# A graph layer on one core: a bias made one step later, marks made once, and the last scalings on two engines

## The chip, the cores and the metric

One core of a Trainium2 chip runs the kernel. The metric is the device time of one execution in microseconds (us): 685.59 us before the change, the median of three runs (685.36 to 687.82 us).

## The reference

The input is a graph of 50,000 nodes with 256 features each (`x`, float32) and 25,000 edges, sorted by target node `dst`, with a source node `src` and 128 edge features each. One attention layer with one head is computed, added to `x` with a relu, and normalised over the features:

```python
h = x @ Wn.T + bn
e = edge_attr @ We.T + be
a = leaky_relu(sum((h[src] + e) * attn, axis=-1), 0.01)    # one score per edge
m = segment_max(a, dst); a = exp(a - m[dst])
a = a / (segment_sum(a, dst)[dst] + 1e-16)                 # softmax per target node
out = segment_sum(h[src] * a[:, None], dst)
x = layernorm(x + relu(out))                               # over 256 features, eps 1e-5
```

The projection is linear, so the kernel sums weighted rows of `x` per target node first and projects the sums.

## The kernel before, in words

**Two tilings.** The nodes stand in 391 tiles of 128 (the last has 80). The edges stand in 313 spans: span g holds all edges whose target lies in 160 consecutive nodes, up to 128 edges, one per partition. `need(t)` is the last span that tile t needs, 0.8 spans a tile.

**Setup** (up to about 90 us). VectorE and TensorE reduce the edge features to one term per edge, in 39 loads. VectorE also works out where each span's edges begin; GpSimd gathers each span's window of source and target indices; `dr` holds the targets relative to the span's first node, with one row for each span (108 partitions, 3 spans each). `dr` goes through DRAM (`dwin_dram`) into `dwin`, laid out by batch. The edge terms go through DRAM too, into `cwin`; the first batch's softmax waits for them at z (L1308).

**Softmax in batches.** The spans are treated in 12 batches of 16 to 32, spans on partitions, edges in the free dimension. VectorE runs a chain for each: masks (L1297 marks in `cont` the edges whose left neighbour has the same target, L1300 turns that into the penalty `neg`, 0 or -3e38), z, leaky, a running maximum forward and backward, shifted, after ScalarE's exponential two running sums, denom, reciprocal, alpha. TensorE turns scores (L1012) and alphas (L1018) between layouts. The steps at which these happen come from two tuples of offsets, CALM and BRISK (lines 130 and 131), the first four batches after batch 0 at the brisk pace; `DONE` is the step by which a batch's scores are there.

**The loop** runs over steps t = 0 to 413, written out for every engine; each engine works through its own list in order, and semaphores tie the lists. For tile t:

- GpSimd gathers the rows of `x` for the spans ahead (L723), into a ring of 64, and for a group of 16 tiles takes the power -1/2 of the variances, `rstd` (L752), at step `ROOT_AT`.
- VectorE makes the weight matrix M of a span (L1361), the scores of spans ahead (L1131), adds the projection to the rows of `x` (X, L1403), takes statistics (L1409), and by groups of 16 tiles (the last groups have 4 and 3) sums, square, variance, `var_e` (L1438, step t+n+4), and the bias `nmr` (L1444, step `OFFSET_AT` = t+n+6), which waits for `rstd`.
- TensorE aggregates a span (L1026) and projects a tile (L1036).
- ScalarE evacuates the aggregate (L869), lays the bias of tile t+2 into the projection's bank (seed, L878; it waits for X of tile t-1), and scales tile t-LAG in place, LAG = 23 (apply, L885): `X * rstd + nmr`.
- SP stores groups of four tiles once they are scaled and loads groups ahead into the ring of 40 tiles.

Of the kernel before, what the change touches and what calls it, by code (L numbers as in the profile page):

```python
# [39 lines left out]
P = 128  # L40
# [44 lines left out]
RX = 40  # L85
# [17 lines left out]
WT_AT, DWIN_AT, DWIN_BACK_AT, TURN_AT, SRC_AT, PARTS_AT = 6, 10, 24, 8, 9, 11  # L103
# [32 lines left out]
MASKS = [None] + [max(0, Z[k] - 3) for k in range(1, NB)]  # L136
# [33 lines left out]
OFFSET_AT = [t + n + 6 for t, n in VGROUPS]  # L170
LAG = VAR + 7
LAST_STEP = NT + LAG

# [22 lines left out]
def gnn_kernel(nc, x, src, dst, edge, Wn, bn, We, be, attn, out):  # L196
    with ExitStack() as ctx:
# [16 lines left out]
        dwin_dram = dram("dwin_dram", [TB * TR, P], F32)  # L214
# [78 lines left out]
        dwin = sb("dwin", [BMAX, NB, P])  # L293
        cwin = sb("cwin", [BMAX, NB, P])
        cont = sb("cont", [BMAX, P + 1])
# [43 lines left out]
        rows_f = part_of_X(2, TB * FIRST_COLS).rearrange("p (a b) -> p a b", a=TB)  # L339
        away = part_of_X(6, TB * P).rearrange("p (a b) -> p a b", a=TB)  # L340
# [58 lines left out]
        s_dwin = sem("s_dwin")  # L399
        s_dwin2 = sem("s_dwin2")  # L400
# [28 lines left out]
        s_srcm = sem("s_srcm")  # L429
        s_srcidx = sem("s_srcidx")  # L430
# [112 lines left out]
        DWIN_LOADS = 16 * len(batch_rows(dwin_dram, 0))  # L543
# [15 lines left out]
        def _(sp):  # L559
# [252 lines left out]
        def _(act):  # L812
# [13 lines left out]
            for c in range(NECH):  # L826
# [11 lines left out]
                if c == DWIN_AT:  # L838
# [4 lines left out]
                if c == DWIN_BACK_AT:  # L843
                    act.wait_ge(s_dwin, 16)
                    for at, rows in batch_rows(dwin_dram, 0):
                        act.dma_start(at(dwin), rows).then_inc(s_dwin2, 16)
# [9 lines left out]
                .then_inc(s_ctab0, 16)  # L856

# [30 lines left out]
            with act.If(windows_fit(act)):  # L888
                exponentials(0)
# [6 lines left out]
                for t in range(LAST_STEP):  # L896
                    if t in EXPO:
                        exponentials(EXPO.index(t))
# [4 lines left out]
                    if 0 <= t - LAG < NT:  # L903
# [199 lines left out]
        def _(dve):  # L1103
# [36 lines left out]
            dve.memset(cont[:, 0:1], 0.0).then_inc(dve_step, 1)  # L1140
            dve.memset(cont[:, P:P + 1], 0.0).then_inc(dve_step, 1)
            steps[0] += 5
# [43 lines left out]
            for k in range(TB):  # L1186
# [11 lines left out]
                .then_inc(s_srcm, 1)  # L1198
            edge_terms(range(TURN_AT, SRC_AT))
# [88 lines left out]
            def softmax(k, *parts):  # L1288

                rows, done = slice(0, BATCHES[k]), 10 * k  # L1290
# [324 lines left out]
```

## Time and profile before

| | |
|---|---|
| median of three runs | 685.59 us |
| profiled execution | 685.43 us |
| its span, first to last instruction | 683.7 us |
| TensorE busy | 595.6 us (87%) |
| VectorE busy | 601.7 us (88%) |
| ScalarE busy | 513.5 us (75%) |
| GpSimd busy | 417.2 us (61%) |
| mean DMA rate | 217 GB/s |

Busy time is the union of an engine's instruction records. Records of one engine overlap a little, so what one instruction costs is read from start to start. Records of TensorE are stretched while it waits in its pipeline. Idle time is put down to the instruction behind it, with what ended it.

### The profile page before, as it was taken

Reading aid. Unit: us, or ns where it says so; the run is one execution under the profiler, and the core shown is the slowest. Engines: PE = TensorE matmul, PEld = TensorE weight load, DVE = VectorE, ACT = ScalarE, POOL = GpSimd, SP = SyncE. Lnnn points to the kernel's source line nnn. Section 1 sums busy time; section 2 is a strip of 40 time slices with the busy share of each in tenths; the row PEclk is TensorE's granted clock in tenths of the full one; section 3 lists DMA queues with packets and bytes.
Section 4 is the critical chain, followed back from the end, with each engine's and each line's share of the span. In section 5 each row is a group of like instructions: output and inputs, shape, how many; then the busy total and the mean of one; then the engine's idle time right before and its main releaser. Section 6 shows DMA issues by size and latency. Waiting matters only on the chain.

```text
span 683.7 us, 12321 instructions
## 1 busy us (share of the span) xinstructions
PE 595.6 (87%) x3105; PEld 521.7 (76%) x3105; DVE 601.7 (88%) x2538; ACT 513.5 (75%) x1164; POOL 417.2 (61%) x370
## 2 busy tenths in 40 slices
PE   1699168989989889899899989999999999999990
PEld 1588167979878778788778878887987888899990
DVE  1599389899999999899899999999999999999871
ACT  3542034578879778689789878988888888899997
POOL 4267677777867857767867787785768670111102
PEclk9999999899999999999999999999999999999996
DMA  8977676156777667577778867776886786665646
GB/s 259 375 250 247 149 237 198 49 172 214 245 209 242 204 193 238 173 229 239 222 212 251 247 208 245 236 231 208 253 251 195 232 241 192 188 209 186 202 158 206
DMA packets 137264, 148.61 MB, mean 217 GB/s; under 512 B 13928, under 2 KB 125695, under 8 KB 137194
## 3 DMA queue, kind: packets, MB, share of 16 engines
q1 hardware_dynamic: 117070, 119.09, 55.2%
q0 software_dynamic: 15536, 26.45, 13.7%
q10 hardware_dynamic: 4588, 2.28, 1.2%
q8 instruction: 27, 0.44, 0.3%
q14 instruction: 43, 0.35, 0.1%
HBM read 111.51 MB, written 56.41 MB: 246 GB/s over the span
## 4 chain that ended last, share of the span: by engine, by line
PE 26%; POOL 25%; DVE 24%; issue 17%; DMA 3%; ACT 3%; SPq 2%; POOLq 0%; ACTq 0%; DVEq 0%
POOL G L723 18%; PE R L1036 17%; PE A L1026 9%; POOL rstd L752 6%; DVE junk L1131 4%; DVE stats L1409 4%; DVE X L1403 4%; DVE M L1361 3%; ACT X L885 2%; DVE X L1118 2%; DVE ea_own L1118 1%; SPq L576 1%; DMA dsw<-ds_table,win_i 1%; DMA X<-in_L_gnn_Wn 1%; DMA c_lin<-c_out 1%
## 5 line engine op out<-in xcount | busy, mean ns | idle before, releaser
L1036 PE MATMUL R<-WT,AT 128*128 128x256 f32 x1564 | 412.2, 390 | 15.4 <-ACT AT L869 13.1
L723 POOL DMA_INDIRECT G<-in_x,srcidx x313 | 328.2, 1049 | 103.8 <-issue 86.4
L1036 PEld LDWEIGHTS R<-WT,AT 128*128 128x128 f32 x1564 | 276.7, 192 | 60.1 <-ACT AT L869 31.8
L885 ACT ACTIVATE X<-X,nmr,rstd 128x256 f32<-128x256 f32 x391 | 227.5, 587 | 11.7 <-DVE nmr L1444 11.4
L878 ACT ACTIVATE R<-bn_all,has_col 128x256 f32<-128x256 f32 x391 | 186.9, 479 | 60.7 <-DVE X L1403 56.8
L1026 PE MATMUL A<-M,G 128*128 128x160 f32 x1252 | 225.1, 303 | 0.7 <-DVE M L1361 0.7
L1026 PEld LDWEIGHTS A<-M,G 128*128 128x128 f32 x1252 | 207.5, 193 | 17.5 <-DVE M L1361 0.8
L1403 DVE SCALAR_TENSOR_TENSOR X<-R,X 128x256 f32<-128x256 f32 x391 | 160.3, 410 | 10.7 <-PE R L1036 10.4
L1409 DVE BATCH_NORM_STATS2 stats<-X 128x6 f32<-128x256 f32 x391 | 161.3, 413 | 0.0
L869 ACT COPY AT<-A 128x320 f32<-128x320 f32 x313 | 128.9, 412 | 33.8 <-PE A L1026 27.8
L752 POOL TENSOR_TENSOR rstd<-var_e,power 128x16 f32<-128x16 f32 (+2 forms) x26 | 74.5, 2866 | 130.6 <-DVE var_e L1438 130.4
L1131 DVE CUSTOM_DVE_ANT_0 junk<-G,u_bc 128x256 bf16<-128x256 f32 x313 | 128.3, 414 | 2.3 <-DMA G<-in_x,srcidx 2.3
L1361 DVE TENSOR_SCALAR M<-iota_f,drel,alpha_col 128x160 f32<-128x160 f32 x313 | 111.5, 357 | 0.1
L949 PEld LDWEIGHTS R<-v_col,X 128*128 128x128 f32 x118 | 29.2, 329 | 5.9 <-ACT X L831 5.9
L949 PE MATMUL R<-v_col,X 128*128 128x1 f32 x118 | 27.9, 329 | 1.9 <-ACT X L831 1.9
L1018 PE MATMUL pS<-ident,alpha 32*128 32x32 f32 (+3 forms) x12 | 3.0, 253 | 29.0 <-DVE alpha L1346 29.0
L831 ACT COPY X<-pC 128x256 f32<-128x256 f32 x20 | 7.5, 373 | 27.7 <-PE pC L942 27.7
L1018 PEld LDWEIGHTS pS<-ident,alpha 32*128 32x128 f32 (+3 forms) x12 | 1.7, 145 | 31.9 <-DVE alpha L1346 31.7
L1444 DVE SCALAR_TENSOR_TENSOR nmr<-sums,rstd 128x16 f32<-128x16 f32 (+2 forms) x26 | 4.5, 174 | 24.0 <-POOL rstd L752 24.0
L1131 DVE DVE_READ_ACCUMULATOR2_ANT score<- 128x1 f32 x313 | 24.4, 78 | 0.0
L861 ACT ACTIVATE w<-shifted 32x128 f32<-32x128 f32 (+3 forms) x12 | 3.6, 303 | 20.2 <-DVE shifted L1326 20.1
L1118 DVE CUSTOM_DVE_ANT_0 X<-X,v_bc 128x128 f32<-128x128 f32 x73 | 16.7, 287 | 0.1
(149 smaller groups left out, 283.5 us busy)
## 6 DMA issues: line engine op xcount, KB each, us to landing
X<-in_x SPq DMA_DIRECT2D x97, 512.0 KB, 5.2
out<-X SPq DMA_DIRECT2D x97, 512.0 KB, 3.4
X<-in_edge_attr SPq DMA_DIRECT2D x21, 320.0 KB, 8.1
ea_own<-in_edge_attr SPq DMA_DIRECT2D x18, 320.0 KB, 7.9
G<-in_x,srcidx POOLq DMA_INDIRECT x313, 3.4
ds_table<-in_dst ACTq DMA_DIRECT2D x1, 1552.0 KB
ds_table<-in_src SPq DMA_DIRECT2D x1, 1552.0 KB
c_table<-c_lin SPq DMA_DIRECT2D x1, 1296.0 KB
```

The lines of the kernel that those rows point to most:

```text
L723: pool.indirect_dma_start(G[:, g % RG, :], None, x, bass.IndirectOffsetOnAxis(ap=srcidx[:, g:g + 1], axis=0), bounds_check=N - 1, oob_is_e ...
L752: pool.tensor_tensor(rstd[:, group], var_e[:, group], power[:, 0:n], ALU.pow)\
L869: act.copy(AT[:, :, at:at + SPAN], A[g % 2][:, 0:KC * SPAN].rearrange("p (c n) -> p c n", c=KC))\
L878: act.activation(projected(t), bn_all[:, :], ACT.Copy, scale=has_col[:, t:t + 1])\
L885: act.activation(tile, tile, ACT.Identity, bias=nmr[:, t:t + 1], scale=rstd[:, t:t + 1])\
L949: mm = pe.matmul(pe_terms[:, at:at + 1], turned_edges(c - 1)[:, e * P:(e + 1) * P], v_col[:, :], start=True, stop=True)
L1026: mm = pe.matmul(A[g % 2][:, c * SPAN:(c + 1) * SPAN], G[:, g % RG, c * P:(c + 1) * P], M[:, g % MR, :], start=True, stop=True)
L1036: mm = pe.matmul(projected(t), AT[:, c, at:at + P], WT[:, c, :], start=False, stop=(c == KC - 1), skip_group_check=True)
L1131: dve.tensor_tensor_reduce(out=junk[:, g % JUNK, :], in0=G[:, g % RG, :], in1=u_bc[:, :], scale=1.0, scalar=0.0, op0=ALU.mult, op1=ALU.add ...
L1361: dve.tensor_scalar(M[:, g % MR, :], iota_f[:, :], drel[:, g:g + 1], alpha_col[:, g:g + 1], ALU.is_equal, ALU.mult).then_inc(s_M, 1)
L1403: dve.scalar_tensor_tensor(out=tile, in0=projected(t), scalar=0.0, in1=tile, op0=ALU.max, op1=ALU.add).then_inc(s_y, 1)
L1409: dve.bn_stats(stats[:, t % STATS, :], X[:, t % RX, :]).then_inc(s_stats, 1)
```

## The change

1. `OFFSET_AT` becomes t+n+7 and LAG becomes 24: nmr is asked for one step later, and so are the scaling and the stores.
2. The tuples: alpha's turn comes two steps after alpha in the brisk pace too, the calm pace is a step shorter, and five batches instead of four are brisk.
3. The marks are made once, in setup, for all spans (108 partitions, 3 x 127 comparisons), with zero columns at both ends; they take the way through DRAM that `dr` took. The penalty of a batch is made by ScalarE, `cont * 3e38 - 3e38`, three steps ahead of z. VectorE's running maximum waits for it.
4. In the last 24 tiles, from 367 on, VectorE scales the odd tiles (12) and ScalarE the even ones. Every scaling waits for its group's nmr; before, only the first of each group did. SP waits for both counts.

```diff
-CALM = (2, 3, 4, 5, 6, 7, 8, 9, 10, 11, 12, 13, 15, 16)
-BRISK = (1, 2, 2, 3, 3, 4, 5, 6, 6, 7, 7, 8, 9, 10)
-PACE = [None] + [BRISK] * 4 + [CALM] * (NB - 5)
+CALM = (2, 3, 4, 5, 6, 7, 8, 9, 10, 11, 11, 12, 14, 15)
+BRISK = (1, 2, 2, 3, 3, 4, 5, 6, 6, 7, 7, 8, 10, 11)
+PACE = [None] + [BRISK] * 5 + [CALM] * (NB - 6)
...
-OFFSET_AT = [t + n + 6 for t, n in VGROUPS]
-LAG = VAR + 7
+OFFSET_AT = [t + n + 7 for t, n in VGROUPS]
+LAG = VAR + 8
...
+def applied_by_dve(t):
+    return t >= NT - LAG and t % 2 == 1
...
# SP
-                    sp.wait_ge(s_apply, min(XGROUP * (q + 1), NT))
+                    by_act, by_dve = applied(min(XGROUP * (q + 1), NT) - 1)
+                    sp.wait_ge(s_apply, by_act)
+                    if by_dve:
+                        sp.wait_ge(s_apply_dve, by_dve)
...
# ScalarE
-                    act.wait_ge(s_dr, 1)
-                    act.dma_start(dwin_dram[:, :].rearrange("(k p) e -> p k e", p=TR), dr[0:TR, :, :])\
-                        .then_inc(s_dwin, 16)
+                    act.wait_ge(s_same, 1)
+                    act.dma_start(cont_dram[:, :].rearrange("(k p) e -> p k e", p=TR), cont_w[0:TR, :, :])\
+                        .then_inc(s_cont_w, 16)
...
+            def penalty(k):
+                rows = slice(0, BATCHES[k])
+                if k == 0:
+                    act.wait_ge(s_cont, CONT_LOADS)
+                else:
+                    act.wait_ge(s_shift, k)
+                act.activation(neg[rows, :], cont[rows, k, :], ACT.Identity, bias=minus_big[rows, 0:1],
+                               scale=BIG).then_inc(s_neg, 1)
...
             def apply(t):
-                if (t, VAR) in VGROUPS or t in (VGROUPS[-2][0], VGROUPS[-1][0]):
-                    act.wait_ge(s_offset, [first for first, _ in VGROUPS].index(t) + 1)
+                act.wait_ge(s_offset, group_of(t) + 1)
...
+                    if t in PENALTY_AT:
+                        penalty(PENALTY_AT.index(t))
...
-                    if 0 <= t - LAG < NT:
+                    if 0 <= t - LAG < NT and not applied_by_dve(t - LAG):
                         apply(t - LAG)
...
# VectorE, setup, behind the masked indices (L1197)
+            dve.memset(cont_w[0:TR, :, 0:1], 0.0).then_inc(dve_step, 1)
+            dve.memset(cont_w[0:TR, :, P:P + 1], 0.0).then_inc(dve_step, 1)
+            steps[0] += 2
+            dve.wait_ge(dve_step, steps[0])
+            dve.tensor_tensor(cont_w[0:TR, :, 1:P], dr[0:TR, :, 1:P], dr[0:TR, :, 0:P - 1], ALU.is_equal)\
+                .then_inc(s_same, 1)
...
# VectorE, softmax
-                    if part == "masks":
-                        if k == 0:
-                            dve.wait_ge(s_dwin2, DWIN_LOADS)
-                        else:
-                            dve.wait_ge(s_alpha, k)
-                        dve.tensor_tensor(cont[rows, 1:P], dwin[rows, k, 1:P], dwin[rows, k, 0:P - 1],
-                                          ALU.is_equal).then_inc(s_soft, 1)
-                        dve.wait_ge(s_soft, done + 1)
-                        dve.tensor_scalar(neg[rows, :], cont[rows, :], -1.0, BIG, ALU.add, ALU.mult)\
-                            .then_inc(s_soft, 1)
...
+                        dve.wait_ge(s_neg, k + 1)
...
# VectorE, loop
+            def apply(t):
+                dve.wait_ge(s_offset, group_of(t) + 1)
+                tile = X[:, t % RX, :]
+                dve.tensor_scalar(tile, tile, rstd[:, t:t + 1], nmr[:, t:t + 1], ALU.mult, ALU.add)\
+                    .then_inc(s_apply_dve, 1)
...
                     if t in SQUARE_AT:
                         group_variance(SQUARE_AT.index(t))
+                    if 0 <= t - LAG < NT and applied_by_dve(t - LAG):
+                        apply(t - LAG)
```

## Rows read from the trace of the kernel before

**Rows 1.** Busy us and instructions by stretch; then TensorE clock, DMA share, GB/s

```profile
400.00:560.00 160.00, 154.47 (x822) 134.01 (x822) 154.93 (x612) 138.64 (x316) 116.57 (x100) 1.00 0.75 230
600.00:650.00 50.00, 50.00 (x280) 45.53 (x279) 44.26 (x160) 46.72 (x108) 8.83 (x3) 1.00 0.64 198
```

**Rows 2.** VectorE's nmr, 128 to 600 us: duration, then its idle time

```profile
L1444 DVE SCALAR_TENSOR_TENSOR nmr<-sums,rstd x20: 174/175/177, 132.7 to 585.1; 128x16 f32<-128x16 f32 x20
...
  POOL rstd L752: 18.8, 20
```

**Rows 3.** Groups of 600 to 667 us: count, busy us, mean ns, idle

```profile
L1403 DVE SCALAR_TENSOR_TENSOR X<-R,X 128x256 f32<-128x256 f32 x52 | 21.7, 417 | 7.0 <-PE R L1036 6.7
```

**Rows 4.** The page's costliest groups: count, busy us, mean ns, idle and releaser

```profile
L723 POOL DMA_INDIRECT G<-in_x,srcidx x313 | 328.2, 1049 | 103.8 <-issue 86.4
...
L1018 PE MATMUL pS<-ident,alpha 32*128 32x32 f32 (+3 forms) x12 | 3.0, 253 | 29.0 <-DVE alpha L1346 29.0
```

**Rows 5.** GpSimd's rstd, 125 to 560 us: duration, then its idle time

```profile
L752 POOL TENSOR_TENSOR rstd<-var_e,power x19: 2928/2976/3317, 129.8 to 558.9; 128x16 f32<-128x16 f32 x19
...
  DVE var_e L1438: 38.8, 14
```

**Rows 6.** VectorE in order of time, 443 to 448 us: start, duration, operation, idle

```profile
443.38 0.27 DVE L1438 TENSOR_SCALAR var_e<-var_n 128x16 f32<-128x16 f32 x1
...
445.54 0.27 DVE L1297 TENSOR_TENSOR cont<-dwin 32x127 f32<-32x127 f32 x1
445.85 0.22 DVE L1300 TENSOR_SCALAR neg<-cont 32x129 f32<-32x129 f32 x1
445.99 0.40 DVE L1403 SCALAR_TENSOR_TENSOR X<-R,X 128x256 f32<-128x256 f32 x1
446.98 0.18 DVE L1444 SCALAR_TENSOR_TENSOR nmr<-sums,rstd 128x16 f32<-128x16 f32 x1 [0.58 <-POOL rstd L752]
```

**Rows 7.** GpSimd in order of time, the same stretch

```profile
443.74 3.21 POOL L752 TENSOR_TENSOR rstd<-var_e,power 128x16 f32<-128x16 f32 x1
```

**Rows 8.** GpSimd's rstd in order of time, 129 to 230 us

```profile
129.75 2.94 POOL L752 TENSOR_TENSOR rstd<-var_e,power 128x16 f32<-128x16 f32 x1 [1.59 <-DVE var_e L1438]
...
155.69 3.32 POOL L752 TENSOR_TENSOR rstd<-var_e,power 128x16 f32<-128x16 f32 x1 [2.66 <-DVE var_e L1438]
...
177.69 3.20 POOL L752 TENSOR_TENSOR rstd<-var_e,power 128x16 f32<-128x16 f32 x1
```

**Rows 9.** VectorE's nmr in order of time, 158 to 160 us

```profile
159.04 0.18 DVE L1444 SCALAR_TENSOR_TENSOR nmr<-sums,rstd 128x16 f32<-128x16 f32 x1 [1.22 <-POOL rstd L752]
```

**Rows 10.** VectorE in order of time, three stretches of setup

```profile
2.81 0.06 DVE L1140 MEMSET cont<- 32x1 f32 x1
...
34.57 0.56 DVE L1197 TENSOR_TENSOR X<-X,dsw 108x384 f32<-108x384 f32 x1
35.05 0.28 DVE L1118 CUSTOM_DVE_ANT_0 X<-X,v_bc 128x128 f32<-128x128 f32 x1
...
85.34 0.28 DVE L1308 TENSOR_TENSOR z<-pS,cwin 16x128 f32<-16x128 f32 x1 [9.02 <-DMA cwin<-c_table,win_i]
```

**Rows 11.** Groups of ScalarE, 350 to 560 us

```profile
L878 ACT ACTIVATE R<-bn_all,has_col 128x256 f32<-128x256 f32 x148 | 70.9, 479 | 22.3 <-DVE X L1403 20.0
...
L861 ACT ACTIVATE w<-shifted 32x128 f32<-32x128 f32 x3 | 0.9, 309 | 0.6 <-DVE shifted L1326 0.5
```

**Rows 12.** VectorE in order of time, 286 to 291 us

```profile
287.72 0.42 DVE L1131 CUSTOM_DVE_ANT_0 junk<-G,u_bc 128x256 bf16<-128x256 f32 x1 [2.12 <-DMA G<-in_x,srcidx]
```

**Rows 13.** VectorE and ScalarE in order of time, from 667 us on

```profile
668.57 0.17 DVE L1444 SCALAR_TENSOR_TENSOR nmr<-sums,rstd 128x16 f32<-128x16 f32 x1 [1.00 <-POOL rstd L752]
...
668.78 11.40 ACT L885 ACTIVATE X<-X,nmr,rstd 128x256 f32<-128x256 f32 x23 [1.24 <-DVE nmr L1444]
```

**Rows 14.** Busy us by stretch at the end, columns as in rows 1

```profile
674.00:675.00 1.00, 0.00 (x0) 0.00 (x0) 0.00 (x0) 1.00 (x3) 0.00 (x0) 0.50 1.00 339
672.00:682.00 10.00, 0.00 (x0) 0.00 (x0) 0.16 (x1) 8.19 (x17) 0.77 (x1) 0.50 0.85 285
```

More of the change, by code:

```diff
@@ L135 @@
     [None] + [DONE[k] + PACE[k][i] for k in range(1, NB)] for i in range(14))
-MASKS = [None] + [max(0, Z[k] - 3) for k in range(1, NB)]
+PENALTY_AT = [None] + [max(0, Z[k] - 3) for k in range(1, NB)]
 def scored_to(t):
@@ L169, with group_of, applied @@
 ROOT_AT = [t + n + 4 for t, n in VGROUPS]
-OFFSET_AT = [t + n + 6 for t, n in VGROUPS]
-LAG = VAR + 7
+OFFSET_AT = [t + n + 7 for t, n in VGROUPS]
+LAG = VAR + 8
 LAST_STEP = NT + LAG
+def group_of(t):
+    return next(v for v, (first, n) in enumerate(VGROUPS) if first <= t < first + n)
+def applied_by_dve(t):
+    return t >= NT - LAG and t % 2 == 1
+def applied(t):
+    by_dve = sum(applied_by_dve(i) for i in range(t + 1))
+    return t + 1 - by_dve, by_dve
 def stages(*parts):
@@ L292, in gnn_kernel @@
         part = sb("part", [P, 2, NM * MS], BF16)
[L293 removed]
+        cont = sb("cont", [BMAX, NB, P + 1])
+        minus_big = sb("minus_big", [P, 1])
         cwin = sb("cwin", [BMAX, NB, P])
[L295 removed]
         neg = sb("neg", [BMAX, P + 1])
@@ L398, in gnn_kernel @@
         s_win = sem("s_win")
-        s_dwin = sem("s_dwin")
-        s_dwin2 = sem("s_dwin2")
+        s_cont_w = sem("s_cont_w")
+        s_cont = sem("s_cont")
         s_ea = [sem(f"s_ea{i}") for i in range(ERING)]
@@ L429, in gnn_kernel @@
         s_srcm = sem("s_srcm")
+        s_same = sem("s_same")
+        s_neg = sem("s_neg")
+        s_apply_dve = sem("s_apply_dve")
         s_srcidx = sem("s_srcidx")
@@ L837, in _ @@
                     act.copy(WT[:, :, :], R[0][:, :].rearrange("p (c d) -> p c d", c=KC)).then_inc(s_WT, 1)
-                if c == DWIN_AT:
-                    act.wait_ge(s_dr, 1)
-                    act.dma_start(dwin_dram[:, :].rearrange("(k p) e -> p k e", p=TR), dr[0:TR, :, :])\
-                        .then_inc(s_dwin, 16)
[L843 to L846, printed above, removed]
+                if c == CONT_AT:
+                    act.wait_ge(s_same, 1)
+                    act.dma_start(cont_dram[:, :].rearrange("(k p) e -> p k e", p=TR), cont_w[0:TR, :, :])\
+                        .then_inc(s_cont_w, 16)
+                if c == CONT_BACK_AT:
+                    act.wait_ge(s_cont_w, 16)
+                    for at, rows in batch_rows(cont_dram, 0):
+                        act.dma_start(at(cont), rows).then_inc(s_cont, 16)
             act.wait_ge(s_cready, 1)
@@ L888, in _ @@
             with act.If(windows_fit(act)):
+                penalty(0)
                 exponentials(0)
@@ L1139, in _ @@
             dve.memset(wrong[:, :], 0.0).then_inc(dve_step, 1)
-            dve.memset(cont[:, 0:1], 0.0).then_inc(dve_step, 1)
-            dve.memset(cont[:, P:P + 1], 0.0).then_inc(dve_step, 1)
-            steps[0] += 5
+            dve.memset(minus_big[:, :], -BIG).then_inc(dve_step, 1)
+            steps[0] += 4
             link(dve.tensor_copy(node0[:, :], node0_i[:, :]))
@@ L1288, in softmax @@
             def softmax(k, *parts):
[L1290 removed]
+                rows, done = slice(0, BATCHES[k]), 8 * k
                 for part in parts:
[L1292 to L1301 removed]
                     if part == "z":
@@ L1310, in softmax @@
                     if part == "leaky":
-                        dve.wait_ge(s_soft, done + 3)
+                        dve.wait_ge(s_soft, done + 1)
                         dve.scalar_tensor_tensor(out=a[rows, :], in0=z[rows, :], scalar=SLOPE,
@@ L1315, in softmax @@
                     if part == "runmax":
-                        dve.wait_ge(s_soft, done + 4)
+                        dve.wait_ge(s_soft, done + 2)
+                        dve.wait_ge(s_neg, k + 1)
                         dve.tensor_tensor_scan(runmax[rows, :], neg[rows, 0:P], a[rows, :], -BIG, ALU.add,
@@ L1319, in softmax @@
                     if part == "segmax":
-                        dve.wait_ge(s_soft, done + 5)
+                        dve.wait_ge(s_soft, done + 3)
                         dve.tensor_tensor_scan(backward(segmax[rows, :]), backward(neg[rows, 1:P + 1]),
@@ L1324, in softmax @@
                     if part == "shifted":
-                        dve.wait_ge(s_soft, done + 6)
+                        dve.wait_ge(s_soft, done + 4)
                         dve.tensor_tensor(shifted[rows, :], a[rows, :], segmax[rows, :], ALU.subtract)\
@@ L1329, in softmax @@
                         dve.wait_ge(s_exp, k + 1)
-                        dve.tensor_tensor_scan(runsum[rows, :], cont[rows, 0:P], w[rows, :], 0.0, ALU.mult,
+                        dve.tensor_tensor_scan(runsum[rows, :], cont[rows, k, 0:P], w[rows, :], 0.0, ALU.mult,
                                                ALU.add).then_inc(s_soft, 1)
                     if part == "segsum":
-                        dve.wait_ge(s_soft, done + 7)
-                        dve.tensor_tensor_scan(backward(segsum[rows, :]), backward(cont[rows, 1:P + 1]),
+                        dve.wait_ge(s_soft, done + 5)
+                        dve.tensor_tensor_scan(backward(segsum[rows, :]), backward(cont[rows, k, 1:P + 1]),
                                                backward(runsum[rows, :]), 0.0, ALU.mult, ALU.max)\
@@ L1337, in softmax @@
                     if part == "denom":
-                        dve.wait_ge(s_soft, done + 8)
+                        dve.wait_ge(s_soft, done + 6)
                         dve.tensor_scalar(denom[rows, :], segsum[rows, :], 1e-16, None, ALU.add)\
@@ L1341, in softmax @@
                     if part == "recip":
-                        dve.wait_ge(s_soft, done + 9)
+                        dve.wait_ge(s_soft, done + 7)
                         dve.reciprocal(rdenom[rows, :], denom[rows, :]).then_inc(s_soft, 1)
                     if part == "alpha":
-                        dve.wait_ge(s_soft, done + 10)
+                        dve.wait_ge(s_soft, done + 8)
                         dve.tensor_tensor(alpha[rows, :], w[rows, :], rdenom[rows, :], ALU.mult)\
@@ L1480, in _ @@
                     scores(range(scored_to(t - 1), scored_to(t)))
-                    for steps_of, name in ((MASKS, "masks"), (Z, "z"), (LEAKY, "leaky"), (RUNMAX, "runmax"),
+                    for steps_of, name in ((Z, "z"), (LEAKY, "leaky"), (RUNMAX, "runmax"),
                                            (SEGMAX, "segmax"), (SHIFT, "shifted"), (RUNSUM, "runsum"),
```

10 lines of the change are left out of this document (5 added, 5 removed).

## The prediction

> **What bounds the kernel now.** I read the busy time by stretch first, then who sat idle for whom. Between 400 and 560 us [rows 1] VectorE is busy 154.9 of 160 us, and what it lacks is almost all one wait: nmr, behind GpSimd's rstd [rows 2], 18.8 us in 20 waits up to 600 us, 0.94 each. TensorE shows 154.5 us there, but its records stretch while the engines behind it hold it up, so I count tiles instead: a tile has 7.2 matmul records (4 for the projection, 4 times 0.8 for the aggregation), and 822 records are 114 tiles, 1.40 us a step. From 600 to 650 us, where the scores are done, 280 records are 38.9 tiles, 1.285 us a step, and now VectorE waits for TensorE (7.0 us between 600 and 667 us, [rows 3]). So TensorE's own pace is 1.285 us; up to about 600 us VectorE sets the pace, and every idle or saved microsecond of it there is worth one until the next engine is late. After 600 us nothing saved on VectorE counts.
>
> GpSimd is the next one. A gather costs it 1.05 us and about 0.28 us of issue [rows 4], 1.33 us; a group of 16 steps has 12 to 15 gathers and an rstd of 3.0 to 3.3 us. Of 19 groups it waited in 14 for VectorE's var_e, 38.8 us together [rows 5]; in the other five var_e was already there or came as it finished its last gather.
>
> All sums are made against the profiled execution, 685.43 us (span 683.7 us and 1.7 us around it); the median of the runs shown, 685.59 us, is 0.02% above it, so I take them as one.
>
> **nmr one step on.** One group shows the pattern [rows 6]: var_e at 443.38, then one and a half steps of other work, then nmr at 446.98 after 0.58 us idle, because rstd ends 3.2 us after it began [rows 7]. Another step of 1.40 us exceeds the mean wait of 0.94 us, so where GpSimd started rstd on time the wait goes: minus 18.8 us. What is late next is GpSimd. In [rows 8] the group from 155.69 to 177.69 took 22.0 us with no wait of GpSimd in it; VectorE needs some 20.6 us for it once the wait that falls into it (1.22 us at 159.0, [rows 9]) and the two mask operations (0.2 us, their share of a group) are gone. The interval before it took 25.9 us with 2.66 us of GpSimd waiting. So GpSimd, slack 2.66 us, loses about 1.3 us in this group against the new VectorE. Its nmr: in the group before, nmr began 159.04 - 155.69 = 3.35 us after the start of rstd, 1.22 of it idle, so VectorE asked for it after 2.1 us, and a step later after 3.5 us; an rstd that starts 1.3 us late and takes 3.2 us is ready after 4.5 us, and 1.0 us of wait stays. I carried this through the other groups in the same way: five of them, those without a wait, keep a stall of 0.5 to 1.7 us, together 5.0 us; elsewhere the slack recovers. Net minus 13.8 us. Bounds: minus 18.8 (GpSimd never late) and minus 5 (late in most groups).
>
> A rule speaks against this. After the change VectorE works while rstd runs, where it now idles at its end. In [rows 6, 7] it ran through most of an rstd already: the comparison at 445.54, which has two inputs in SBUF, took 0.27 us inside the rstd of 443.74 to 446.95, and no VectorE operation there stands still. The Trainium skill, "SBUF — State Buffer", section "Who interferes with whom", has it that a VectorE instruction with two SBUF inputs, or in a 2-port mode, and a GpSimd instruction that reads SBUF exclude each other: the later one waits to the end. By that rule the whole 18.8 us would come back as blocked VectorE time; by the rows none does, and I go by the rows.
>
> **Equal neighbours marked once.** Twelve comparisons and twelve penalties leave VectorE. In [rows 6] they push X from 445.54 to 445.99: 0.45 us a batch. The first pair was hidden in the 9.0 us wait of z [rows 10], the last falls at step 350, where TensorE is the bound: 10 x 0.45 = minus 4.5 us. ScalarE gets twelve activations of 32x129, by the nearest row (w, 0.31 us mean, [rows 11]) 0.3 us each; in 350 to 560 us it idles 22.3 us ahead of seeds, mostly for VectorE [rows 11], over 5 us a batch, so I take nothing; without that cover it would be 11 x 0.3 = 3.3 us. The penalty's own wait is for a batch finished 30 steps before; behind it stand exponentials, evacuations and seeds, none held up. In setup the one comparison of 108x381 and two memsets stand behind the masked-index addition at 34.57, whose like of 108x384 takes 0.48 us until the next one starts; the memsets take 0.06 us each [rows 10], and the comparison waits for them: plus 0.7 us. VectorE runs from there to the setup's last term without idling, so it lands on the path (bounds 0 and 0.9). The store of the marks is held on ScalarE's queue by this comparison, which is done 1.5 us before that point is reached: nothing.
>
> **Paces.** alpha's turn two steps on removes waits of TensorE: 29.0 us at that line [rows 4], one of them before the loop. VectorE never waited for TensorE between the first few steps and 600 us, so I count nothing, but it is the reserve that TensorE needs below. The fifth batch at the brisk pace spreads its 32 scores over 30 steps instead of 24, and at the narrowest place 9 instead of 5 gathered spans lie ahead of the scores: the 2.12 us wait on a gather at 287.7 [rows 12] goes, minus 2.1 us (bound 0).
>
> **TensorE in light groups.** At 1.285 us a step a group takes TensorE 20.6 us, what VectorE needs in the light groups after the change, and there are counts and turns besides. Five such groups, 0.3 us each: plus 1.5 us. Bounds 0 (its lead out of the heavy groups covers it) and 6 (all of the 1.2 us gained in each).
>
> **The end.** ScalarE now scales 23 tiles from 668.78 on in 11.4 us, 0.50 us each; nmr before it waits for rstd, not for a step [rows 13], so one step of lag costs nothing. With 12 tiles on each engine ScalarE needs 6 us. No row has VectorE's operation; X of the same 128x256 takes it 0.40 us [rows 6], which I take, and ScalarE's own 0.50 us is the upper bound: 4.8 to 6 us for twelve, beside ScalarE (a gain of its own it can't be, they are added). Both engines would be through 4.7 us earlier. But the stores are nearly full: a microsecond in which they run moves at a rate of 339 GB/s at share 1.00, and from 672 to 682 us the share is 0.85 [rows 14]. At that rate the 27 tiles from 364 on (26 of 131 KB and one of 82), 3.5 MB, need 10 us whatever the engines do. Only the idle 15%, 1.5 us, is to be had, less the later start of the first groups, as VectorE's tile 367 and 371 come behind statistics: minus 1.2 us (bounds 0 and minus 4.7). The waits added to ScalarE's scalings and to SP's last stores are on work that is done when they are reached.
>
> **Sum.** -13.8 - 4.5 - 2.1 + 0.7 + 1.5 - 1.2 = -19.4 us: 685.4 - 19.4 = **666.0 us**, the forecast; its own range is 660 to 673 (stalls 0 to 10, the other bounds not all at once). Chance 0.62.
>
> **Rivals.**
> 1. GpSimd or TensorE takes the place of the wait more widely: stalls in half of the groups, 12 us, instead of 5, and TensorE 4 us instead of 1.5: 666 + 9.5 = 675.5. For it: five groups without slack, a TensorE within 5% of the new step. Against: 38.8 us of GpSimd's waiting. 0.17.
> 2. All goes through: no stall kept, TensorE never late, the end worth 2 to 4.7 us: 685.4 - 18.8 - 4.5 - 2.1 + 0.7 - 2 = 658.7, at best 656. Against: the groups without slack. 0.09.
> 3. The change doesn't free the wait: VectorE is shut out for the rest of rstd, as an instruction behind nmr now meets GpSimd's reads. Then 13.8 - 1.5 us come back: 666.0 + 12.3 = 678.3. Against it: the 0.27 us comparison inside rstd [rows 6, 7]. 0.06. (It is what the Trainium skill, "SBUF — State Buffer", "Who interferes with whom", would give here.)
> 4. Slower: every one of the 391 scalings on ScalarE now carries a wait, where 26 did. ScalarE is busy 46.7 of 50 us at TensorE's pace [rows 1], 1.20 us a step. It decides from 0.085 us per added wait after 600 us and from about 0.14 us before. At 0.25 us the loop keeps 1.45 us a step to 600 us, as now, and the last 68 steps grow by 0.165 us: 685.4 + 11.2 = 696.6. Against: the seeds carry such waits already, at 0.48 us mean. 0.06.
>
> **Numbers.** The range to hold 8 in 10 runs from 656 to 678. About 0.5%, 3.4 us, is what a measurement of this kernel can tell from no change. Faster by more: 0.89 (the forecast, rival 2, most of 1 and half of 3); within: 0.05 (the upper ends of 1 and 3); slower: 0.06 (rival 4).
>
> **What would show it.** Idle before nmr up to 600 us at about 5 us, not 18.8, all in groups where GpSimd's rstd begins late; no comparison and penalty on VectorE, 12 penalties on ScalarE; setup's srcidx 0.7 us later; steps of 1.33 to 1.34 us between 400 and 560; no wait on a gather near 287 us; the last scaling some 4 us sooner after nmr, but the last store only about 1 us. The forecast is wrong if VectorE's waits on TensorE appear well before 580 us, if rstd grows past 3.3 us or M inside it does, or if ScalarE has no waiting left.

## The result, and the profile after

The changed kernel takes **667.14 us** (median; 666.66 to 668.90), the kernel before, run on the same chip, 686.50 us (685.36 to 687.82): a ratio of 0.972, 95% interval 0.969 to 0.975. The forecast was 666.0. The profiled execution took 667.58 us, of it 665.9 us span, against 685.43 and 683.7.

Three stretches add up to the span in every run below: the lead-in (to the start of the first X), the **loop** (from there to the end of TensorE's last matmul) and the **end** (from there to the end of the span). Before they were 95.2, 572.6 and 15.9 us; after, 99.0, 551.4 and 15.4. So the loop lost 21.2 us, the end 0.5, and the lead-in came out 3.8 us longer in this one execution. The forecast for the three was -18.9, -1.2 and +0.7.

Busy time by stretch, columns as in [rows 1], whose stretches these are:

```profile
400.00:560.00 160.00, 157.63 (x873) 142.10 (x872) 158.50 (x630) 146.48 (x337) 114.81 (x96) 1.00 0.79 241
600.00:650.00 50.00, 50.00 (x279) 45.41 (x278) 42.20 (x145) 46.89 (x108) 7.65 (x3) 1.00 0.59 184
```

VectorE is busy 158.5 of 160 us instead of 154.9, and it gets more done in them: 873 matmul records against 822. From 600 us on, TensorE's pace is what it was: 279 records against 280.

VectorE's nmr from 128 to 600 us, and GpSimd's rstd from 125 to 560 us, each with the idle time that ended at it (the answers to [rows 2] and [rows 5]):

```profile
L1474 DVE SCALAR_TENSOR_TENSOR nmr<-sums,rstd x21: 152/175/209, 135.3 to 588.2; 128x16 f32<-128x16 f32 x21
its engine sat idle before it (us, times) until:
  POOL rstd L774: 6.9, 8
```

```profile
L774 POOL TENSOR_TENSOR rstd<-var_e,power x19: 2927/2977/3317, 131.8 to 543.3; 128x16 f32<-128x16 f32 x19
its engine sat idle before it (us, times) until:
  DVE var_e L1468: 15.4, 8
```

The wait fell from 18.8 us in 20 groups to 6.9 in 8; GpSimd's own waiting for var_e from 38.8 us in 14 groups to 15.4 in 8. Of the 21 roots up to 600 us seven now start 0.4 to 2.5 us after their var_e (before: two, by 0.65 and 1.40), and five of these seven hold 6.0 us of nmr's wait. One such group, VectorE first and then GpSimd in order of time (start, duration, operation, idle):

```profile
386.60 0.14 DVE L1468 TENSOR_SCALAR var_e<-var_n 128x16 f32<-128x16 f32 x1
...
389.83 0.34 DVE L1391 TENSOR_SCALAR M<-iota_f,drel,alpha_col 128x160 f32<-128x160 f32 x1
390.10 0.41 DVE L1165 CUSTOM_DVE_ANT_0 junk<-G,u_bc 128x256 bf16<-128x256 f32 x1
390.44 0.07 DVE L1165 DVE_READ_ACCUMULATOR2_ANT score<- 128x1 f32 x1
390.44 0.41 DVE L1433 SCALAR_TENSOR_TENSOR X<-R,X 128x256 f32<-128x256 f32 x1
392.17 0.17 DVE L1474 SCALAR_TENSOR_TENSOR nmr<-sums,rstd 128x16 f32<-128x16 f32 x1 [1.32 <-POOL rstd L774]
```

```profile
386.65 1.06 POOL L745 DMA_INDIRECT G<-in_x,srcidx  x1 [0.30 <-issue]
388.02 1.15 POOL L745 DMA_INDIRECT G<-in_x,srcidx  x1 [0.30 <-issue]
389.19 2.94 POOL L774 TENSOR_TENSOR rstd<-var_e,power 128x16 f32<-128x16 f32 x1
```

var_e is there at 386.74, but GpSimd still has two gathers ahead of the root, starts it 2.45 us late, and nmr waits 1.32 us. Beside it stands the answer to the third rival: junk, with both inputs in SBUF, runs inside this rstd at 0.41 us, its mean in the whole kernel, as M does at 0.34 us. In all, 32 of the 313 junk lie wholly inside an rstd, at a mean of 416 ns against 413 for all. By the Trainium skill, "SBUF — State Buffer", section "Who interferes with whom", the junk of 390.10 would have stood until 392.1; the trace does not agree.

In setup, VectorE in order of time (the answer to [rows 10]):

```profile
34.91 0.56 DVE L1230 TENSOR_TENSOR X<-X,dsw 108x384 f32<-108x384 f32 x1
35.42 0.06 DVE L1232 MEMSET X<- 108x3 f32 x1
35.43 0.06 DVE L1233 MEMSET X<- 108x3 f32 x1
35.55 0.56 DVE L1236 TENSOR_TENSOR X<-dr 108x381 f32<-108x381 f32 x1
36.02 0.29 DVE L1152 CUSTOM_DVE_ANT_0 X<-X,v_bc 128x128 f32<-128x128 f32 x1
```

The new instructions take 36.02 - 35.42 = 0.60 us on the spot, close to the 0.7 of the forecast, but only 0.3 us of it reaches the gathers' index: from dr to srcidx is 3.83 us before and 4.12 after, as VectorE's later wait of 0.26 us for TensorE's transposes, which before had, is gone. The other 3.5 us of the lead-in are not the change's. Most of them are the store of the setup's terms (c_out to c_lin), which took 5.2 us before and 8.0 here, and between 4.9 and 7.6 us in four runs that have the setup of before. TensorE's granted clock was 0.50 from 28 to 99 us of this execution and 1.00 there in the others, but that is not the cause: from the first z to the first X it took 9.96 us here and 9.95 in the kernel with the end undone.

At the end, ScalarE's and VectorE's scalings in order of time, and the busy time of eight us (answers to [rows 13] and [rows 14]):

```profile
651.40 6.00 ACT L916 ACTIVATE X<-X,nmr,rstd 128x256 f32<-128x256 f32 x12 [1.24 <-DVE nmr L1474]
...
655.32 2.67 DVE L1481 TENSOR_SCALAR X<-X,rstd,nmr 128x256 f32<-128x256 f32 x8
```

```profile
655.00:663.00 8.00, 0.00 (x0) 0.00 (x0) 2.75 (x9) 2.41 (x5) 0.21 (x1) 0.54 1.01 332
```

The last scaling ends 7.5 us after TensorE, 4.8 us sooner than the 12.4 of before, but the DMA engines are full (share 1.01 at 332 GB/s), and the last store lands 1.0 us before the span ends.

### The profile page after: what moved, and what is told of

It reads as the page before. It is cut to its first block, busy times and chain, and to the rows that moved or that the text cites. A ratio compares the mean times of both kernels' runs of the same rounds, so it can differ in the third digit from the quotient of the medians.

```text
span 665.9 us, 12330 instructions
## 1 busy us (share of the span) xinstructions
PE 582.5 (87%) x3105; PEld 515.9 (77%) x3105; DVE 600.5 (90%) x2528; ACT 509.3 (76%) x1164; POOL 418.9 (63%) x370
## 4 chain that ended last, share of the span: by engine, by line
DVE 43%; PE 28%; POOL 12%; issue 9%; DMA 4%; SPq 2%; ACT 1%; POOLq 0%; DVEq 0%
PE R L1070 18%; PE A L1060 9%; DVE junk L1165 8%; POOL G L745 8%; DVE X L1433 8%; DVE stats L1439 8%; DVE M L1391 6%; POOL rstd L774 4%; DVE X L1152 2%; DVE ea_own L1152 1%; DMA c_lin<-c_out 1%; SPq L595 1%; DMA dsw<-ds_table,win_i 1%; DVE rdenom L1373 1%; DVE edges_at L1410 1%
## 5 line engine op out<-in xcount | busy, mean ns | idle before, releaser
L1070 PE MATMUL R<-WT,AT 128*128 128x256 f32 x1564 | 405.0, 386 | 11.2 <-ACT AT L901 10.7
L916 ACT ACTIVATE X<-X,nmr,rstd 128x256 f32<-128x256 f32 x379 | 221.4, 587 | 4.1 <-DVE nmr L1474 4.1
L841 ACT ACTIVATE G<-ones_sq 128x1024 f32<-128x1024 f32 x16 | 16.7, 1063 | 0.0
L1410 DVE TENSOR_REDUCE edges_at<-counted 120x16 bf16<-120x192 bf16 x27 | 13.5, 501 | 0.9
```

What stands on the lines that cost most here:

```text
L1070: mm = pe.matmul(projected(t), AT[:, c, at:at + P], WT[:, c, :], start=False, stop=(c == KC - 1), skip_group_check=True)
```

## Experiments

Eleven kernels. "Loop" and "end" are of one profiled execution each; the idle columns are VectorE's ahead of nmr and of X (the first eight left out) up to 600 us. They count every gap, while the rows of waits further down leave out gaps up to 0.15 us, start at 100 us and include the first X.

| kernel | median us | ratio to before, 95% | first X | loop | end | nmr idle | X idle |
|---|---|---|---|---|---|---|---|
| before | 685.6 | | 95.2 | 572.6 | 15.9 | 18.8 | 1.3 |
| after | 667.14 | 0.969 to 0.975 | 99.0 | 551.4 | 15.4 | 7.1 | 1.7 |
| nmr undone | 678.18 | 0.986 to 0.991 | 97.8 | 564.1 | 16.3 | 19.9 | 0.0 |
| nmr alone | 671.75 | 0.975 to 0.981 | 100.4 | 554.2 | 15.8 | 2.6 | 1.6 |
| masks undone | 668.29 | 0.971 to 0.977 | 97.9 | 553.6 | 15.5 | 4.8 | 1.3 |
| paces undone | 670.68 | 0.975 to 0.981 | 98.7 | 554.9 | 15.6 | 4.0 | 3.1 |
| end undone | 666.46 | 0.969 to 0.975 | 97.0 | 551.9 | 15.9 | 7.2 | 2.1 |
| two steps | 661.98 | 0.961 to 0.967 | 97.4 | 547.1 | 15.3 | 2.2 | 2.4 |
| two steps, masks undone | 665.02 | 0.965 to 0.971 | 99.1 | 548.7 | 15.3 | 0.3 | 2.0 |
| few stores | 665.52 | 0.966 to 0.971 | 99.5 | 551.6 | 14.4 | 7.2 | 1.3 |
| root on ScalarE | 660.73 | 0.960 to 0.965 | 97.7 | 547.3 | 14.8 | 0.0 | 2.6 |
| the same, masks undone | 665.30 | 0.968 to 0.973 | 96.3 | 551.3 | 14.8 | 0.0 | 2.2 |
| the same, few stores | 654.25 (one run) | | 95.7 | 545.9 | 10.9 | 0.0 | 2.8 |

How far one profile can be trusted is seen in it too: the first X comes anywhere from 95.2 to 100.4 us, and the loops of "root on ScalarE" and of the same with few stores, which differ in nothing before the last stores, lie 1.5 us apart.

**nmr back at its old step.** In the changed kernel:

```diff
-OFFSET_AT = [t + n + 7 for t, n in VGROUPS]
-LAG = VAR + 8
+OFFSET_AT = [t + n + 6 for t, n in VGROUPS]
+LAG = VAR + 7
```

> The changed kernel with part 1 undone (nmr at t+n+6, scaling 23 steps behind); the rest of the change stays. Theory, the forecast's step: VectorE's idle time before nmr comes back, from 8 to about 22 us, and with it 13 to 14 us: 680 to 682 us against the changed kernel's 667.1. Rival: the wait only changes its place, since GpSimd is as late as before and VectorE gets ahead through the other parts: idle before nmr returns but GpSimd waits less, and the time is 668 to 672 us.

**nmr one step on, alone,** in the kernel before (the same two lines the other way round):

> The kernel before with part 1 alone: nmr at t+n+7, scaling 24 steps behind. Theory: with VectorE less sped up GpSimd is less late, so this part alone is worth 14 to 16 us of the loop: 670 us, idle before nmr about 5 us. Rival: the parts only work together (the paces' longer waits of TensorE show once VectorE doesn't idle): 675 us or more, with waits of X before 580 us.

Undone it costs 12.7 us of loop and 11 us of time; alone it gives 18.4 us of loop and 15 us of time (686.7 before in that comparison). VectorE's waits in the two, 100 to 600 us (us, times, longest):

```profile
DVE nmr L1474 <- POOL rstd L774: 19.9, 20, 1.5
```

```profile
DVE X L1403 <- PE R L1036: 2.9, 5, 1.0
DVE junk L1131 <- DMA G<-in_x,srcidx: 2.3, 2, 1.9
DVE nmr L1444 <- POOL rstd L752: 2.2, 5, 0.8
```

The first row is of the kernel without the step: the whole wait is back, in 20 of 21 groups. The other three are of the step alone: only 2.2 us of the wait stay. So the step by itself frees nearly all of the wait, and the 6.9 us of the changed kernel appear when the other parts make VectorE faster still. With the kernel before and the changed one, the two also show what the other parts are worth: 8.5 us of loop without the step (572.6 to 564.1), and only 2.8 with it (554.2 to 551.4).

**Masks and penalty back on VectorE** (the comparison and the penalty of each batch on VectorE, none in setup):

```diff
-            dve.tensor_tensor(cont_w[0:TR, :, 1:P], dr[0:TR, :, 1:P], dr[0:TR, :, 0:P - 1], ALU.is_equal)\
-                .then_inc(s_same, 1)
...
+                    if part == "masks":
+                        dve.tensor_tensor(cont[rows, 1:P], dwin[rows, k, 1:P], dwin[rows, k, 0:P - 1],
+                                          ALU.is_equal).then_inc(s_soft, 1)
```

> The changed kernel with part 3 undone: the marks and the penalty are made by VectorE in each batch again, nothing of it in setup. Theory: ten pairs of 0.45 us come back, 4.5 us, and 0.7 us of setup goes: 671 us. The first M then starts 0.6 us sooner if setup's price is VectorE's comparison, and 3.7 us sooner if the marks' way through DRAM or ScalarE's penalty had also delayed the edge terms. Rival: setup's loss and ScalarE's twelve penalties eat what VectorE gains: 666 to 668 us.

The loop is only 2.2 us longer, and the time 1.2 us, less than the measurement can tell. Up to the 341st X, VectorE's busy time grew by 4.4 us (476.3 to 480.7), as the 4.5 forecast had it, but its idle time shrank by 2.3 (9.7 to 7.5), all of it ahead of nmr. That pointed to GpSimd: a slower VectorE makes it less late.

**Paces back:**

```diff
-CALM = (2, 3, 4, 5, 6, 7, 8, 9, 10, 11, 11, 12, 14, 15)
-BRISK = (1, 2, 2, 3, 3, 4, 5, 6, 6, 7, 7, 8, 10, 11)
-PACE = [None] + [BRISK] * 5 + [CALM] * (NB - 6)
+CALM = (2, 3, 4, 5, 6, 7, 8, 9, 10, 11, 12, 13, 15, 16)
+BRISK = (1, 2, 2, 3, 3, 4, 5, 6, 6, 7, 7, 8, 9, 10)
+PACE = [None] + [BRISK] * 4 + [CALM] * (NB - 5)
```

> The changed kernel with part 2 undone: the two tuples of paces and four brisk batches as before. Theory: the wait on a gather near 285 us comes back, 2 us: 669 us; TensorE's longer waits for alpha cost nothing. Rival: with VectorE faster TensorE has no reserve, its waits for alpha of 2 to 3 us in the brisk batches reach VectorE as waits of X, 5 us or more: 672 us or above.

The loop is 3.4 us longer, the time 3.5. VectorE's waits from 100 to 600 us:

```profile
DVE X L1433 <- PE R L1070: 4.0, 7, 1.2
DVE nmr L1474 <- POOL rstd L774: 3.7, 7, 1.2
DVE junk L1165 <- DMA G<-in_x,srcidx: 3.4, 3, 2.1
```

The wait on gathers is back at 3.4 us (in three places between 263 and 287 us, where the changed kernel has none), more than the 2.1 us of [rows 12], probably because a faster VectorE reaches the gathers earlier. X's waits for TensorE grew too, from 2.2 to 4.0 us: the two steps given to alpha's turn were worth something after all. Against both, nmr's idle time fell by 3.1 us, GpSimd once more.

Where X waits, TensorE's clock had fallen. TensorE in order of time in this kernel, then eight us of it and the same eight of the changed kernel (columns as in [rows 1]):

```profile
116.88 1.03 PE L1070 MATMUL R<-WT,AT 128*128 128x256 f32 x4
...
121.12 0.28 PE L1052 MATMUL pS<-ident,alpha 16*128 16x16 f32 x1 [2.68 <-DVE alpha L1376]
121.33 2.08 PE L1070 MATMUL R<-WT,AT 128*128 128x256 f32 x4
```

```profile
120.00:128.00 8.00, 6.88 (x21) 5.98 (x22) 6.89 (x28) 2.53 (x7) 6.17 (x7) 0.57 0.27 68
```

```profile
120.00:128.00 8.00, 7.96 (x42) 6.91 (x43) 8.00 (x34) 4.36 (x11) 6.17 (x7) 1.00 0.25 61
```

TensorE waits 2.68 us for alpha, its granted clock is at 0.50, the lower of its two levels, from 120.7 to 127.5 us, the four matmuls of a projection take 2.08 us instead of 1.03, and X waits 0.69 and 0.78 us at 126 and 128 us. The changed kernel waits 1.45 us for the same alpha and keeps 1.00. The three kernels with the old paces (before, nmr alone, this one) have two or three such stretches of 3.4 to 6.8 us between 117 and 248 us; the ten with the new paces have none there. That the wait for alpha is what lowers the clock is not shown: a wait of 2.31 us at 197 us, in the kernel before, had no fall behind it.

**The last scalings back on ScalarE alone:**

```diff
 def applied_by_dve(t):
-    return t >= NT - LAG and t % 2 == 1
+    return False
```

> The changed kernel with part 4 undone: ScalarE scales all tiles. Theory: the last scaling ends some 5 us later after TensorE's last matmul (12.4 us instead of 7.0), but the stores set the end, and the time grows by 0.4 to 1.2 us: 667.5 to 668.4 us. Rival: the engines set the end: 4.7 us more, 671.8 us.

The end is 15.9 us against 15.4, and the medians cannot be told apart (666.46 and 667.14). ScalarE's last scaling ends 12.4 us after TensorE instead of 7.5, and the same eight us of the end read:

```profile
655.00:663.00 8.00, 0.00 (x0) 0.00 (x0) 0.00 (x0) 6.30 (x13) 0.00 (x0) 0.50 0.86 289
```

Without the second engine the stores run at share 0.86, with it at 1.01: only that gap was to be had, and the medians show nothing of it.

**nmr yet another step on:**

```diff
-OFFSET_AT = [t + n + 7 for t, n in VGROUPS]
-LAG = VAR + 8
+OFFSET_AT = [t + n + 8 for t, n in VGROUPS]
+LAG = VAR + 9
```

> The changed kernel with nmr asked for one more step later (t+n+8) and scaling 25 steps behind. Theory: the 8 us of idle time that are left before nmr are GpSimd starting rstd 0.8 to 2.5 us late; one more step of 1.35 us covers most of it: idle before nmr under 2 us up to 600 us, the stretch from the first X to TensorE's last matmul 4 to 6 us shorter than 551.4, 662 us in all. GpSimd's lateness stays. Rival: GpSimd's own work now sets the pace, lateness grows from group to group until the wait is back: 666 to 668 us, idle before nmr 5 us or more.

nmr's idle time falls to 2.2 us, the loop by 4.3 us, the time by 5.2: faster than the changed kernel, though GpSimd starts its root up to 4.05 us late in it. One more step of cover hides most of that.

**Two steps, masks undone** (both edits above):

> The same with marks and penalties made by VectorE in each batch, as before the change. With nmr one step later (u_masks) their undoing cost 2.2 us of the loop where ten pairs of 0.45 us make 4.5, and the idle time before nmr fell by 2.3 us. Theory: the rest of the masks' worth was given back as waits for rstd; with nmr two steps later there is no such wait to take it, so the loop here is 4 to 5 us longer than nmr_two's. Rival: 0.45 us a pair was too much for it, since instructions next to each other overlap or TensorE takes it: 2 us again.

The loop is 1.6 us longer and the time 3.0, not the 4 to 5 us expected. GpSimd's lateness still took part of it (nmr idle 2.2 against 0.3 us), so this run did not separate the two; the next pair does.

**The root moved to ScalarE.** GpSimd's power goes; ScalarE makes the root in two activations, a step apart, from one set of tables that has both functions and is loaded once:

```diff
-                    if t in ROOT_AT:
-                        pool.wait_ge(s_var_e, v + 1)
-                        pool.tensor_tensor(rstd[:, group], var_e[:, group], power[:, 0:n], ALU.pow)\
-                            .then_inc(s_rstd, 1)
...
+            act.add_instruction(mybir.InstLoadActFuncSet(act_func_set_id=6, ...))
...
+                act.wait_ge(s_var_e, v + 1)
+                act.activation(log_e[:, t:t + n], var_e[:, t:t + n], ACT.Ln).then_inc(s_log, 1)
...
+                act.wait_ge(s_log, v + 1)
+                act.activation(rstd[:, t:t + n], log_e[:, t:t + n], ACT.Exp, scale=-0.5).then_inc(s_rstd, 1)
```

> The changed kernel with the inverse root of the variances moved from GpSimd to ScalarE: per group two ScalarE activations (Ln, then Exp with scale -0.5) of 128x16, two steps apart, in place of GpSimd's 3.0 us power; nmr stays where the change put it. Theory (GpSimd's late rstd is what is left of the nmr wait, and nothing else is behind it): nmr's waits before 600 us fall from 7.1 to under 1 us, and the loop (first X to TensorE's last matmul) from 551.4 by that much to 544 to 545; timed 659 to 661 us against 667.1 of the changed kernel. Rival (TensorE is next in line, so that what VectorE saves comes back as waits of X): X's waits before 600 us grow from 1.7 to 5 us or more and the loop stays at 548 or above; timed 663 or more. ScalarE has over 20 us idle between 350 and 560 us, so some 0.6 us a group should not show on it.

> The same as root_act, with the masks' part undone (the twelve comparisons and twelve penalties back on VectorE, no comparison in setup). Theory (masks were worth only 2.2 us in the changed kernel because GpSimd's lateness took the rest back): with GpSimd out of the way they are worth their full price, and the loop is 4 to 5 us longer than in root_act, with no nmr wait in either. Rival (the 0.45 us a batch is hidden behind other work of VectorE or of TensorE, whatever GpSimd does): loop at most 2.5 us longer than in root_act.

VectorE's waits from 100 to 600 us with the root on ScalarE (the one line there is), and ScalarE's groups from 350 to 560 us:

```profile
DVE X L1443 <- PE R L1080: 2.5, 7, 0.4
```

```profile
L906 ACT ACTIVATE R<-bn_all,has_col 128x256 f32<-128x256 f32 x153 | 73.2, 478 | 13.8 <-DVE X L1443 12.8
...
L923 ACT ACTIVATE rstd<-log_e 128x16 f32<-128x16 f32 x9 | 1.9, 216 | 0.3
L918 ACT ACTIVATE log_e<-var_e 128x16 f32<-128x16 f32 x9 | 1.8, 202 | 0.0
```

No wait for the root is left, for two activations of 0.2 us a group; ScalarE still idles 13.8 us ahead of its seeds. The time is 660.73 us, the lowest median of the kernels that do the whole work, though the 661.98 of two steps cannot be told from it (the intervals overlap, and the loops are 547.3 and 547.1). The loop is 547.3, not the 544 to 545 expected: 7.1 us of nmr's wait went, and only 4.1 us of loop with it. Up to the 341st X, VectorE's idle time fell by 6.4 us (9.7 to 3.3) while its busy time rose by 2.3 (476.3 to 478.6). It rose at M (by 2.9 us, taken from start to start); X's and junk's durations did not change. VectorE's M from 100 to 560 us, in the changed kernel and here:

```profile
L1391 DVE TENSOR_SCALAR M<-iota_f,drel,alpha_col 128x160 f32<-128x160 f32 x255 | 90.3, 354 | 0.0
```

```profile
L1401 DVE TENSOR_SCALAR M<-iota_f,drel,alpha_col 128x160 f32<-128x160 f32 x258 | 93.8, 364 | 0.0
```

Of these M, 31 take over 0.4 us instead of 10, and every one of them overlaps a gather of GpSimd. Why there are more of them when GpSimd makes no roots is not shown. X's waits rose from 1.7 to 2.6 us, so TensorE took one of them, not the five of the rival.

With the masks undone on top, the loop is 4.0 us longer and the time 4.6 (the intervals of the two ratios do not overlap). With GpSimd out of the way the masks are worth their full price; what they lacked in the changed kernel went with nmr's wait, behind GpSimd.

**Few stores,** twice: in the changed kernel, then with the root on ScalarE. Both kernels leave out most of the output from tile 364 on (group 91): one partition of each tile is stored.

```diff
                     for rows, at in group_parts(out, q):
+                        if q >= 91:
+                            rows, at = rows[0:1], at[0:1]
                         sp.dma_start(rows, at).then_inc(s_xout[q % XSLOTS], 16)
```

> The changed kernel, but of the groups from tile 364 on only one partition's row of each tile is stored, so the last 3.5 MB of stores are left out. Theory: the stores set the end; without them it follows the last scaling, 7 us after TensorE's last matmul, by a store's 2 us and the 1 us after it: 10 us instead of 15.4, 661.7 us. Rival: the end is tied to something else (SP's waits and issues, a fixed time behind the last store): 14 us or more, 666 us.

> root_act with the stores of the last output groups (from group 91 on) cut to one partition, as in the earlier run with few stores; the output of those rows is left out. There the end did not follow the stores: the closing DRAIN of GpSimd took 9.30 us from GpSimd's last instruction, in this as in every kernel so far. Here GpSimd has no root to do at the end. Theory (that DRAIN is the floor of the end): it starts before TensorE's last matmul, and the span ends 11 to 12 us after TensorE's last matmul, when the last tiny store is waited for, against 14.4 us in the earlier run. Rival (something else, such as instruction loads of an engine's queue, holds the end): 14 us or more again.

The first missed: the stores were done, yet the end fell by 1.0 us only, to 14.4. SyncE's waits near the end, in the first and in the second:

```profile
SPq L212 <- PEq L212: 3.4, 1, 3.4
```

```profile
SPq L212 <- PEq L212: 0.2, 1, 0.2
```

Line 212 is the barrier that closes the program. The row names TensorE, which had been through for 14 us; the engine that came last was GpSimd, whose closing DRAIN the records of its sequencer show. Start and end of that DRAIN, length, and the span's end:

```
before                 673.01  682.31   9.3   683.7
after                  655.35  664.65   9.3   665.9
end undone             653.20  662.50   9.3   664.8
two steps              648.42  657.72   9.3   659.8
few stores             655.94  665.24   9.3   665.5
root on ScalarE        542.25  551.62   9.4   659.8
the same, few stores   538.80  548.17   9.4   652.5
```

It takes 9.3 to 9.4 us in all thirteen kernels, and where GpSimd ends with a root it starts 0.1 to 0.3 us behind it. In the first of the two kernels here SyncE's own DRAIN was over at 662.0 us, and what the span's end waited for is GpSimd's. In the changed kernel it ends 1.2 us before the span does, so stores alone can't bring the end below 14.4 us, where this run stands. With the root on ScalarE GpSimd's last work is a gather (537.5 to 538.5 us in the kernel that stores all), the DRAIN is over before TensorE is, and with few stores the end falls to 10.9 us (one run), nearly as the second expectation had it.

## Why the prediction came out as it did

The total held: -19.4 us by the medians, -17.8 by the two profiled executions, against a forecast of -19.4. That it held to a tenth is luck, as its terms missed both ways. VectorE's own time adds up; in us, from the start of the first X to the start of the 341st (what an instruction costs is taken from its start to the next one's, without idle time):

| | before | after | change | forecast |
|---|---|---|---|---|
| whole stretch | 507.1 | 486.0 | -21.1 | -18.9 |
| idle ahead of nmr | 18.8 | 7.1 | -11.8 | -13.8 |
| idle ahead of X, for TensorE | 2.8 | 0.9 | -1.8 | +1.5 |
| idle ahead of junk, for a gather | 2.1 | 0.0 | -2.1 | -2.1 |
| comparisons and penalties, with the idle time between them | 4.5 | 0.0 | -4.5 | -4.5 |
| everything else | 478.9 | 478.0 | -0.9 | 0 |

1. **nmr, -18.8 + 5.0.** The mechanism is shown: the step alone takes 16.3 of 18.8 us of the wait away, and undoing it brings 19.9 back. The stalls that GpSimd keeps measured 6.9 to 7.1 us, not 5.0. Five groups keep 0.65 to 1.74 us, together 6.0. Four of them are among the five that the prediction named, those in which GpSimd had no wait before; the fifth is another (1.32 us), and 1.0 us lies in small waits where GpSimd began on time. The step's working had the stalls come from VectorE's speed after the whole change, and so they do (2.6 us when the step stands alone); the carry through the groups was too kind to GpSimd by 2 us.
2. **Masks, -4.5.** The price is right where it is paid: 4.5 us left VectorE, and they are worth 4.0 of loop where GpSimd is out of the way. Undone in this kernel they cost only 2.2, as 2.3 us of nmr's wait go with them. The stalls of the first term are reckoned for a VectorE without masks, so the two terms hold as a sum, but neither is what its part is worth alone. ScalarE took the penalties for nothing that shows: 0.39 us each, not 0.3, and its seeds still idled 13.5 us between 350 and 560 us (22.3 before, [rows 11]).
3. **Paces, -2.1.** Undone they cost 3.4 us. The wait on the gather is gone, as forecast. Costing alpha's turn at nothing was wrong by about a microsecond and a half (X's idle time, 1.7 to 3.1 us in the table). The prediction read that VectorE never waited for TensorE between the first few steps and 600 us, but the kernel before has two waits of X, 0.69 and 0.66 us at 123 and 125 us, behind a stretch of 6.8 us at the clock 0.50, and neither is in the changed kernel.
4. **Setup, +0.7.** 0.6 us on VectorE, 0.3 on the path, as the prediction took VectorE to run there without idling and passed over its wait of 0.26 us. The lead-in's 3.8 us are in the main the scatter of a store.
5. **TensorE in light groups, +1.5: the term furthest out.** Together with alpha's turn the sum had X wait 1.5 us more, and it waits 1.8 us less up to the 341st X. Up to 600 us, the first eight X left out, the waits went from 1.3 to 1.7 us, nearly all of the 1.7 from 585 us on.
6. **The end, -1.2.** -0.5 by the profiles, and nothing that the medians can tell. The reason given, that the stores are nearly full, is borne out by share 1.01 with and 0.86 without the second engine. The size was too high, and one floor was not seen: GpSimd's closing DRAIN, 1.2 us below.

So the misses in the loop are 2.0 us of stalls one way, 3.3 of TensorE and 0.9 of the rest the other. Parts undone one by one add up to 12.7 + 2.2 + 3.4 = 18.3 us, less than the 21.2 that the loop lost; the step alone and the other parts alone add up to 18.4 + 8.5 = 26.9, more than it. The difference of 5.7 us in the second sum is nearly what GpSimd keeps as nmr's wait.

Of the rivals, the first was right in kind (GpSimd did take more, 7 us, not 12; TensorE did not), the second is what the kernel with the root on ScalarE nearly reached (660.7 against 658.7), the third is refuted by junk inside rstd, the fourth by ScalarE's scalings, 587 ns each as before, with 4.1 us of idle time in all 379. Steps from 400 to 560 us are 873 / 7.2 = 121 tiles or 1.32 us by the count of the prediction (forecast 1.33 to 1.34). That count is off, as it takes all records for those of tiles: X counted itself gives 117 tiles against 112, 1.37 against 1.43 us. The gain of 0.06 us a step is the forecast's. From 600 to 650 us, too, six of the 280 records are not of tiles, which makes TensorE's own pace 1.31 us, not 1.285.

## What to carry to other kernels

When a wait is freed, ask at once how late the engine behind it will be, and charge that to every other saving too: a microsecond saved on the bounding engine is worth less than its length as soon as a second engine is about as late, and it shows its price only when that engine is relieved (masks: 2.2 us, then 4.0). What undoing one part costs is therefore not that part's share of the gain. Where an engine carries both the gathers and a slow small operation, one way out is to give the operation to another engine: two activations of 0.2 us did as much for the loop as a further step of lag (547.3 and 547.1), and took GpSimd out of the end. An end that does not follow its stores has another floor; look for the engine that reaches the closing barrier last, by the time its own work ended, not by the name in the wait.

## What the runs showed of the hardware, unexpected

- GpSimd's closing DRAIN takes 9.3 us where its last work is a root and 9.4 where it is a gather, in all thirteen kernels. Where the last root ends at 655.8 us (few stores), the span can't end before 665.2.
- A 128x16 root costs GpSimd's power 2.9 to 3.3 us, and ScalarE 0.20 us (Ln) and 0.21 us (Exp).
- VectorE's scaling with two scalars per partition, 128x256, takes 0.41 us by itself and 0.33 us in a row (eight in 2.67 us); ScalarE's takes 0.50 us in a row (twelve in 6.00).
- TensorE's four matmuls of a projection take 1.03 us at the granted clock 1.00 and 2.08 us at 0.50, to which it was seen to fall for 3.4 to 6.8 us within the loop.
- VectorE's M, 128x160, takes 0.35 us as a rule and up to 0.59 where it overlaps a gather of GpSimd; all that took over 0.4 us between 100 and 560 us, in the changed kernel and with the root on ScalarE, overlap one.
- The store of the setup's terms took between 4.9 and 8.0 us from run to run, which shifts the start of the loop by as much: small edits are better compared by the loop's length than by the span.

A shorter lag at the end, now that the DRAIN can be moved out of the way, is not measured: a kernel for it, expected at 657 to 658.5 us, gave no result.
